# Attention values kept in DRAM without their columns of ones, and loaded head by head

**Profiler page.** One profiled execution on the slowest core, in us unless ns is written; L12 is line 12 of the kernel. 1 busy time (PEld: TensorE's weight loads), 2 busy tenths in 40 slices (PEclk: granted clock), 3 DMA queues, 4 the chain that ended last, 5 costly groups with the idle time before them and its releaser, 6 DMA issues. The chain is left out here.

```text
span 3724.1 us, 58265 instructions
## 1 busy us (share of the span) xinstructions
PE 3443.1 (92%) x20083; PEld 2069.3 (56%) x20083; DVE 1391.2 (37%) x3265; ACT 1750.4 (47%) x2521; POOL 254.9 (7%) x316
## 2 busy tenths in 40 slices
PE   4999999999999999999999999487979889888997
PEld 2555555555555555555555555266855445457886
DVE  4222122222222122122121222525467768676565
ACT  3444444444444444444444444325526556554433
POOL 0000000000000000000000000060011111112211
PEclk9999999999999999999999999588969999999998
DMA  6100000100000100000100000394344344332212
GB/s 243 63 18 18 12 18 18 35 18 18 12 18 18 35 18 18 18 18 12 40 18 12 18 18 20 117 329 159 104 95 69 53 64 70 64 96 88 68 56 79
DMA packets 138539, 211.02 MB, mean 57 GB/s; under 512 B 12688, under 2 KB 102704, under 8 KB 137264
## 3 DMA queue, kind: packets, MB, share of 16 engines
q1 hardware_dynamic: 129968, 182.12, 17.9%
q0 software_dynamic: 8320, 25.17, 2.0%
HBM read 129.38 MB, written 77.59 MB: 56 GB/s over the span
## 5 line engine op out<-in xcount | busy, mean ns | idle before, releaser
L479 ACT ACTIVATE probs<-f_ps 128x1024 f32<-128x1024 f32 x1027 | 981.8, 1024 | 1097.3 <-PE f_ps L371 1097.3
L383 PE MATMUL acc<-probs,nat 128*64 128x512 f32 x4096 | 963.6, 602 | 0.0
L383 PEld LDWEIGHTS acc<-probs,nat 128*64 128x64 f32 x4096 | 259.8, 136 | 501.7 <-issue 420.0
L371 PE MATMUL f_ps<-uv_high 64*128 64x512 f32 x2054 | 446.1, 431 | 2.2 <-issue 1.2
L924 ACT ACTIVATE att_probs<-att_st 128x1024 f32<-128x1024 f32 (+3 forms) x388 | 297.4, 812 | 278.9 <-PE att_st L853 278.6
L371 PE MATMUL f_ps<-uv_low,uv_high 64*128 64x512 f32 x2054 | 404.8, 390 | 0.0
L371 PE MATMUL f_ps<-uv_high,uv_low 64*128 64x512 f32 x2054 | 401.2, 387 | 0.0
L836 PE MATMUL att_s<-att_k_stack,att_q_stack 96*128 96x512 f32 x836 | 299.6, 408 | 54.4 <-issue 31.6
L530 DVE TENSOR_TENSOR total<-misc,total 128x512 f32<-128x512 f32 x132 | 91.3, 692 | 548.1 <-PE misc L395 548.1
L959 DVE CUSTOM_DVE_ANT_0 att_unused<-att_s,att_mask 128x128 bf16<-128x128 f32 (+3 forms) x554 | 254.6, 484 | 92.0 <-PE att_s L836 88.0
L510 DVE TENSOR_SCALAR proj<-misc 128x512 f32<-128x512 f32 x132 | 91.3, 692 | 495.5 <-PE misc L412 495.5
(11 more groups left out here) (222 smaller groups left out, 4366.1 us busy)
## 6 DMA issues: line engine op xcount, KB each, us to landing
w<-packed_factors SPq DMA_DIRECT2D x68, 512.0 KB, 3.8
sorted_rows<-zeros SPq DMA_DIRECT2D x72, 128.0 KB, 2.0
moe_rows<-sorted_rows SPq DMA_DIRECT2D x72, 128.0 KB, 2.0
sorted_out<-moe_res SPq DMA_DIRECT2D x72, 128.0 KB, 1.7
att_k_stack<-qk_high SPq DMA_DIRECT2D x36, 256.0 KB, 7.2
att_q_stack<-qk_high SPq DMA_DIRECT2D x72, 128.0 KB, 6.1
att_v_win<-v_aug SPq DMA_DIRECT2D x18, 512.0 KB, 9.9
packed_factors<-factor_records SPq DMA_DIRECT2D x8, 1024.0 KB, 9.8
```

What stands on the lines that cost most here:

```text
L371: last = nc.tensor.matmul(f_ps[:, RUN_OF[s][1], h, :], mine[part, kind, rows], other[part, 1 - kind, cols], start=(n == 0), stop=(n == 2))
L383: last = nc.tensor.matmul(acc[h * R:(h + 1) * R, :], nat[par][:, kind, blk, h * R:(h + 1) * R], probs[:, n % 2, i, h, :], start=(blk == 0) ...
L479: nc.scalar.activation(probs[:, n % 2, i, :, :], f_ps[:, i, :, :], ACT.Sigmoid).then_inc(probs_ready, 1)
```

**Timings so far.**

- median of 3 runs: 3728.01 us (3725.44 to 3730.28)
- profiled execution, its own time: 3725.57 us
- span of the profiled execution: 3724.1 us
- TensorE busy (matmul): 3443.1 us, 92%
- VectorE, ScalarE, GpSimd busy: 1391.2, 1750.4, 254.9 us
- mean granted TensorE clock: 0.962
- moved by DMA: 211.02 MB in 138,539 packets

**Task.**

```python
h = 16; hd = 16
q = (x @ wq).reshape(b, s, H, hd)
k = (x @ wk).reshape(b, s, H, hd)
v = (x @ wv).reshape(b, s, H, hd)
scores = jnp.einsum('bqhd,bkhd->bhqk', q, k) / np.sqrt(hd)
scores = jnp.where(causal, scores, finfo.min)
attn = softmax(scores)
o = jnp.einsum('bhqk,bkhd->bqhd', attn, v).reshape(b, s, d)
```

**Patch.** The values are kept as 256 columns for each token in place of 512: the stage's buffers lose their columns of ones, GpSimd no longer fills them, and each store is 512 KB. In the attention GpSimd fills each of the four value slots with ones once, and a turn's values come in four loads, one for each head, each of 16 columns (64 bytes) for 8 x 128 tokens, into every second block of 16 columns of the slot.

```diff
-        v_rows = [sb(f"v_rows{i}", [P, 4, HEADS, 2 * HD], F32) for i in range(2)]
+        v_rows = [sb(f"v_rows{i}", [P, 4, HEADS, HD], F32) for i in range(2)]
...
-                    sp.dma_start(v_aug.rearrange("(t p) n -> p t n", p=P)[:, bass.ds(c * 4, 4), :],
+                    sp.dma_start(v_tok.rearrange("(t p) n -> p t n", p=P)[:, bass.ds(c * 4, 4), :],
                                  v_rows[par][:, :, :, :].rearrange("p t h e -> p t (h e)")).then_inc(stored, 16)
...
-            for i in range(2):
-                nc.gpsimd.memset(v_rows[i][:, :, :, HD:], 1.0).then_inc(ones_set, 1)
...
-            dve.wait_ge(ones_set, 2)
...
-                        nc.vector.tensor_copy(v_rows[par][:, :, ct * 8:ct * 8 + 8, 0:HD],
+                        nc.vector.tensor_copy(v_rows[par][:, :, ct * 8:ct * 8 + 8, :],
...
-                    v_src = v_aug[bass.ds(b * seq, seq), bass.ds(hq * P, P)]
+                    v_src = v_tok[bass.ds(b * seq, seq), bass.ds(hq * 64, 64)]
...
-                sp.dma_start(v_win[slot][:, :, :], v_src.rearrange("(t p) n -> p t n", p=P)).then_inc(v_in[slot], 16)
+                for h in range(4):
+                    sp.dma_start(v_win[slot][:, :, 2 * HD * h:2 * HD * h + HD],
+                                 v_src[:, HD * h:HD * (h + 1)].rearrange("(t p) n -> p t n", p=P)).then_inc(v_in[slot], 16)
...
-                sp.wait_ge(set_up[slot], 2)
+                sp.wait_ge(set_up[slot], 3)
...
         def _(pool):
+            for i in range(2):
+                nc.gpsimd.memset(v_win[i][:, :, :], 1.0).then_inc(set_up[i], 1)
             nc.gpsimd.memset(mask[:, :], 0.0).then_inc(mask_set, 1)
...
+                nc.gpsimd.memset(v_win[i][:, :, :], 1.0).then_inc(set_up[i], 1)
...
-                    pe.wait_ge(v_in[par], lap * 16 + 16)
+                    pe.wait_ge(v_in[par], lap * 64 + 64)
```

More of the change, by code:

```diff
@@ L569, with stage_qkv @@
 BIG = -1.0e37
-def stage_qkv(nc, held, zh, zl, raw, w_in, early, routing, cleared, z_rows, scattered, qk_high, qk_low, v_aug, ident, ntok):
+def stage_qkv(nc, held, zh, zl, raw, w_in, early, routing, cleared, z_rows, scattered, qk_high, qk_low, v_tok, ident, ntok):
     CH = ntok // CHUNK
@@ L592, in stage_qkv @@
         v_t = sb("v_t", [P, 2, CHUNK], F32)
-        v_rows = [sb(f"v_rows{i}", [P, 4, HEADS, 2 * HD], F32) for i in range(2)]
+        v_rows = [sb(f"v_rows{i}", [P, 4, HEADS, HD], F32) for i in range(2)]
         ps = ctx.enter_context(nc.psum_tensor("qkv_ps", [P, 6, CHUNK], F32))
         v_ps = ctx.enter_context(nc.psum_tensor("qkv_v_ps", [P, 2, CHUNK], F32))
-        w_rounded, w_split, ones_set = sem("w_rounded"), sem("w_split"), sem("ones_set")
+        w_rounded, w_split = sem("w_rounded"), sem("w_split")
         proj_ready, high_ready, low_ready = sem("proj_ready"), sem("high_ready"), sem("low_ready")
@@ L698, in stage_qkv, with stage_attention @@
     return stored, 16 + 48 * CH
-def stage_attention(nc, qk_high, qk_low, v_aug, o_raw, ident, waited, batches, seq):
+def stage_attention(nc, qk_high, qk_low, v_tok, o_raw, ident, waited, batches, seq):
     HQ = HEADS // 4
@@ L761, in rows @@
                         return d[base + hq * 64:base + hq * 64 + 64, b * seq:(b + 1) * seq]
-                    v_src = v_aug[b * seq:(b + 1) * seq, hq * P:(hq + 1) * P]
+                    v_src = v_tok[b * seq:(b + 1) * seq, hq * 64:(hq + 1) * 64]
                 else:
@@ L797, in _ @@
                 sp.wait_ge(qk_in[slot], 144 * loads)
-                sp.wait_ge(v_in[slot], 16 * loads)
+                sp.wait_ge(v_in[slot], 64 * loads)
                 sp.wait_ge(top_in[slot], 16 * ((TURNS + 1 - slot + SLOTS - 1) // SLOTS))
@@ L1944, in seq_preln @@
     qk_low = scratch("qk_low", (4 * P, ntok))
-    v_aug = scratch("v_aug", (ntok, HEADS * 2 * HD))
+    v_tok = scratch("v_tok", (ntok, D))
     with ExitStack() as whole:
@@ L1984, in seq_preln @@
                 qkv_stores = stage_qkv(nc, held, yh, yl, qkv_raw, qkv_in, early, routing, (cleared, 16 * routing.blocks), y_kept, scattered, qk_high,
-                                       qk_low, v_aug, ident, ntok)
+                                       qk_low, v_tok, ident, ntok)
             stage_experts(nc, expert_raw, expert_in, sources, routing, (scattered, 16 * RANKS * (ntok // P)), qkv_stores, ident,
@@ L1990, in seq_preln @@
             o_raw = ctx.enter_context(nc.sbuf_tensor("o_raw", [P, batches * (HEADS // 4), seq], F32))
-            stage_attention(nc, qk_high, qk_low, v_aug, o_raw, ident, waited, batches, seq)
+            stage_attention(nc, qk_high, qk_low, v_tok, o_raw, ident, waited, batches, seq)
             hh = late.enter_context(nc.sbuf_tensor("h_high", [P, KT, ntok], F32R, side="right"))
```

**Effect.** The kernel needs nearly the same time, 0.28% less.

| | before | after |
|---|---|---|
| median of 20 runs each | 3729.38 us | 3718.61 us |
| range of the runs | 3725.25 to 3733.83 us | 3710.64 to 3724.62 us |
| ratio, 95% interval | | 0.9972 (0.9965 to 0.9978) |
| profiled execution, its own time | 3725.57 us | 3718.13 us |
| span of the profiled execution | 3724.1 us | 3716.6 us |

The account below looks back on a forecast made before the run. Transfers were taken to bound the projection stage, where 4.2 MB less saves 9 to 10 us; in the attention nothing waits, and slot memsets cost zero to 1 us. Sum: 3728 - 9.5 = 3718.5 us, range 3711 to 3727.

Parts of the forecast that it names:

- the price of a small piece: Attention's value loads: 29 ns per 64-byte piece, as for 512 bytes; values take 7.5 us, some 4 us more.
- The projection's gain: Projection stage: halved value stores move 4.2 MB less, 11 us at about 375 GB/s, counted as 9 to 10 us.
- the sum: Whole kernel: 3728 - 9.5 = 3718.5 us.
- the cut that the forecast made for the matmuls: Projection's last pair, no longer sharing with scatters, may be paced by matmuls: 11 us counted as 9 to 10 us.
- the forecast's slower case: Attention: 136 ns per small piece, values take 35 us, 16 turns some 10 us longer, near 3880 us; slower chance 0.09.
- The attention was forecast to lose 0 to 1 us: Attention: nothing waits for the longer load burst; memsets of the value slots cost zero to 1 us.

**Why the prediction was right on the time and wrong on the price of a small piece.**

**Main cause.** The program is faster because it stores 4.2 MB less in a stage where the DMA engines set the pace. When every value store was issued a second time, into a tensor that nobody reads, the kernel took 3731.72 us in place of 3718.61 us; before the change it takes 3729.38 us. The stretch from the first projection matmul to the first expert matmul is 120.1 us before, 110.8 us after and 121.8 us with the second store. The change left the number of value stores and of their pieces as it was, so the gain is that of the bytes.

**The projection's gain was forecast as 9 to 10 us; it was 9.3 us.** The forecast took 4.2 MB at about 375 GB/s, 11 us, and cut it where the matmuls would take over. The saving reached TensorE as forecast: its wait inside the stage fell from 18.0 to 12.1 us, and its wait for the experts' first rows from 18.3 to 16.0 us. GpSimd's memsets of the store's buffers were rightly left out of the sum: with both put back the kernel took 3716.4 us.

**Where in the stage the saving falls short, and why, was forecast wrongly.** The stage stores its tokens in four pairs of chunks, and a pair's first store follows when all stores of the pair before have landed. The forecast took 1 to 2 us off because the last pair might be paced by its matmuls. The starts of the first store of each pair show the shortfall one interval earlier. Before, the pairs follow each other after 29.13, 28.73 and 25.38 us; after the change, after 26.51, 24.77 and 24.99 us. So the first two intervals gained 2.6 and 4.0 us and the third only 0.4 us. The last pair gained 3.0 us: from its first store to the first load of the experts' rows 19.7 us (2513.17 to 2532.84) became 16.7 us (2502.21 to 2518.88). Of this gain 0.8 us was lost behind it, from that load to the first expert matmul (4.9 us before, 5.6 us after).

The third interval was not paced by its matmuls. At its end ScalarE waited for the value store as long after the change as before, 11.68 and 11.90 us:

```profile
2509.88 2.07 ACT L671 ACTIVATE qkv_high<-qkv_ps 128x512 fp32r<-128x512 f32 x4 [11.68 <-DMA v_aug<-qkv_v_rows]
```

```profile
2498.92 2.07 ACT L669 ACTIVATE qkv_high<-qkv_ps 128x512 fp32r<-128x512 f32 x4 [11.90 <-DMA v_tok<-qkv_v_rows]
```

What came in between are the scatters of token rows (128 KB each), which share the DMA engines with the stores. GpSimd issues its 64 scatters at its own pace, one every 1.28 us in both kernels. The third interval begins 10.6 us earlier after the change (2477.22 in place of 2487.79 us), but the last scatter is issued only 5.3 us earlier (2492.3 in place of 2497.6 us). So the scatters issued in the three intervals went from 23, 23 and 8 to 21, 20 and 12. The DMA view of the third interval, before and then after, shows more traffic of the scatters (q0) in the place of bytes that the stores (q1) no longer move:

```profile
DMA packets 3634, 7.55 MB, mean 297 GB/s; under 512 B 256, under 2 KB 256, under 8 KB 3634
q1 hardware_dynamic: 3168, 6.29, 69.1%
q0 software_dynamic: 466, 1.25, 14.3%
```

```profile
DMA packets 3840, 7.08 MB, mean 283 GB/s; under 512 B 320, under 2 KB 1344, under 8 KB 3840
q1 hardware_dynamic: 3168, 5.24, 60.9%
q0 software_dynamic: 672, 1.84, 21.3%
```

This interval carries 0.47 MB less and the second 1.50 MB less (9.23 to 7.73 MB), where the store alone would give each 1.05 MB. With every value store issued twice, 5 scatters fell into the third interval, and it took 24.7 us with all the bytes back. No run changed the scatters alone, so their part is read from these traces. The total of 9 to 10 us was therefore partly luck: the cut that the forecast made for the matmuls has about the size of what was lost elsewhere.

**The price of a small piece was taken from a piece eight times as large, and was too high; the sum on it was wrong too.** The forecast let each 64-byte piece cost the 29 ns of a 512-byte piece. At that price a turn's values take 7.4 us (256 pieces on each engine) where they took 1.9 us (64 pieces), 5.6 us more; the forecast wrote 4 us, and let the burst of a turn's loads grow from 15 to about 19 us. In the turn around 3,000 us the burst ran from 3004.83 us to about 3019.6 us before, 14.8 us, and from 2996.96 us to about 3012.0 us after, 15.0 us. That turn was a long one before: from the packets of all 16 turns, the time from a turn's first load to its last piece of values has a median of 13.7 us before (13.2 to 15.8) and 15.0 us after (13.6 to 17.5). The DMA view after, 3008 to 3016 us in 40 slices of 0.2 us, shows the end of the burst:

```profile
GB/s 94 83 105 75 76 59 21 10 9 9 9 45 112 124 69 45 67 90 75 28 0 0 0 0 0 0 0 0 0 0 0 0 0 0 0 0 0 0 0 0
DMA packets 3582, 0.24 MB, mean 30 GB/s; under 512 B 3578, under 2 KB 3578, under 8 KB 3582
q1 hardware_dynamic: 3582, 0.24, 39.5%
```

The nine slices from 3010.2 to 3012.0 us sum to 655 GB/s x 0.2 us = 131 KB, or 2,048 pieces, 128 on each engine, in 1.8 us: some 14 ns for a piece. The queue's line gives the same, 0.395 x 8 us x 16 / 3582 = 14 ns. That is an estimate from one burst. It is half the assumed price, and a 136 ns piece, on which the forecast's slower case (near 3880 us) rested, is far off. The error was harmless: the next transfer on that queue, the row of maxima that the next turn needs, is sent some 30 us after the burst began, and the burst used about half of that time either way.

The Trainium skill, "DMA: Bandwidth & Descriptors", section "Specifications", gives 512 bytes as the least transfer for line rate. This trace agrees that 64 bytes lie below it: while only 64-byte pieces were left the queues moved 45 to 124 GB/s in most slices, where the 512-byte pieces at the end of a turn's burst before the change reached 280. That 512 bytes are enough it does not show, since 280 GB/s lies below the 412 GB/s that the projection reached.

**The attention was forecast to lose 0 to 1 us; the runs show no loss.** One profile of the changed kernel has the attention 3.9 us longer. Of these, 3.4 us are matmul time: the same 3,164 matmuls were busy for 534.03 us in place of 530.66 us, at a mean granted clock of 0.92 in place of 0.93, and no engine waited for a value load. With the loads by head alone and the old wide store, the kernel took 3729.31 us beside 3728.78 us, ratio 0.9998 (0.9989 to 1.0007), which leaves room for 2.6 us at most. With one load of 256-byte pieces in place of four of 64-byte pieces it took 3718.61 us, the same as the changed kernel. And a program with the very loads of the changed kernel, in which GpSimd's memsets were put back, has an attention 2.7 us shorter in its profile. A price of small pieces is therefore not shown, and one of up to about 2.6 us is not ruled out; why the clock granted in the attention differs from profile to profile was not settled.

**What to carry to other kernels.**

Bytes are worth their time only in the stage where the transfers set the pace: here 4.2 MB less in the projection gave 9.3 us, while half the value bytes in the attention, which has slack, gave nothing that shows. Traffic with a pace of its own, as the scatters here, does not move along when such a stage gets shorter, and takes part of the room that the saved bytes leave. Padding that a later stage needs as constants belongs in the later stage's buffers, filled once, when the stage that stores it is limited by transfers and the stage that loads it is not. Before pricing a cut into small pieces, compare the burst with the time until something waits behind it; and before a few microseconds between two profiles of a program of 3,700 us are put down to the change, look whether they are waits or matmul time at another granted clock, and run one half of the change alone.

**What the runs showed of the hardware.**

Four loads of 1,024 pieces of 64 bytes, one behind the other, held the sync queue for 8.90 us. The timeline of that queue after the change, start and duration in microseconds:

```profile
3000.27 0.84 SPq L770 DMA_DIRECT2D att_q_stack<-qk_low  x2
3001.31 8.90 SPq L775 DMA_DIRECT2D att_v_win<-v_tok  x4
3026.81 0.52 SPq L780 DMA_DIRECT2D att_q_stack<-att_top_t  x1
```

and in the run with one load of 1,024 pieces of 256 bytes:

```profile
3001.47 0.84 SPq L770 DMA_DIRECT2D att_q_stack<-qk_low  x2
3002.52 0.39 SPq L774 DMA_DIRECT2D att_v_win<-v_tok  x1
3028.04 0.51 SPq L778 DMA_DIRECT2D att_q_stack<-att_top_t  x1
```

Issuing one value load took 0.38 to 7.33 us (median 0.44), where it took 0.39 to 0.43 us before and in the run with one load. In the turn shown the third of the four took 7.08 us, and the fourth was issued behind it:

```profile
3002.51 7.08 SPq L775 DMA_DIRECT2D att_v_win<-v_tok  x1
```

```profile
3009.77 0.44 SPq L775 DMA_DIRECT2D att_v_win<-v_tok  x1
```

From 3009.4 to 3010.2 us the DMA engines moved only 9 to 10 GB/s. Whether it is the size of the pieces or their number that holds the queue was not tried, as the run with one load has both larger and fewer pieces. It delayed nothing else here, since the queue had no other work until 3026.81 us.

In the projection the queues kept 383 to 412 GB/s over nine slices of 3.1 us before the change and 373 to 411 GB/s over eight after it, mostly stores and scatters into DRAM. The Trainium skill, "DMA: Bandwidth & Descriptors", section "Bandwidth", puts the ceiling of the fabric at 435 GB/s, and the trace stays below it. The same section gives about 358 GB/s for each core when both cores that share a part of the DRAM stream at once; the trace of this program, which runs on one core, lies above that.
